# Ternary weights quantised in the MLP half, state operations moved forward, weight remainders in pieces, and the out-projection in two halves

## The edit

Ternary weights: the first matrix, until now made in eight pieces in attention steps 6 to 10 and 12 to 14, is made in four pieces in the MLP half, with its own semaphores, between the GELU remainders. State operations: in the steps whose moments GpSimd makes, `kv_state` is called ahead of the second `q_features`. The low parts of w1 and w2: eight pieces in attention steps 3 to 10 instead of two whole ones behind steps 2 and 3. Out-projection: tiles 0 and 1 stay ahead of the numerators, tiles 2 and 3 come behind numerator tiles 0 and 1, and the residual is halved in the same way. GpSimd's first addition for the MLP half waits for the last key features. The buffers of the first phase stand in another order (left out of the diff, with the semaphores' names).

```diff
--- before.py
+++ after.py
...
@@ -235,7 +236,8 @@
         FIRST, LAST = 5, 11
         SIDE = 300
         HEAD = 6
-        F1_PARTS, F2_PARTS = 8, 4
+        QUARTERS = 4
+        tern_done, below_done = (tern1_done, tern2_done), (below1_done, below2_done)
 
         def last_bank(t):
 
@@ -355,7 +357,7 @@
                 attention_step(i)
 
             sp.wait_ge(s_stored, 16 * (S - 4))
-            sp.wait_ge(w_lo, 2)
+            sp.wait_ge(w_lo, 8)
             sp.dma_start(x_in[:], rows_of(x_dram, 0)).then_inc(s_x, 16)
             sp.dma_start(r_sb[:], rows_of(src_rows, 0)).then_inc(s_res, 16)
             attention_step(S - 2)
@@ -430,10 +432,18 @@
                                         row_out[:].rearrange("p (o d) -> p o d", o=1).broadcast_to([P, T, D]),
                                         ALU.add).then_inc(xb_done, 1)
 
-            def low_part(raw, parts, n):
-
-                pool.wait_ge(w_hi, n + 1)
-                nc.gpsimd.tensor_tensor(parts[1], raw, parts[0].bitcast(F32), ALU.subtract).then_inc(w_lo, 1)
+            def low_piece(k):
+
+                size = C * F // 4
+                part = slice(k % 4 * size, (k % 4 + 1) * size)
+                rows = slice(k % 4 * M // 4, (k % 4 + 1) * M // 4)
+                if k < 4:
+                    raw = w_scaled[:, part]
+                    high, low = (w[:].rearrange("p a b -> p (a b)")[:, part] for w in w1s)
+                else:
+                    raw, high, low = w2_raw[:, rows], w2_hl[:, rows, 0:D], w2_hl[:, rows, D:2 * D]
+                pool.wait_ge(w_hi, k // 4 + 1)
+                nc.gpsimd.tensor_tensor(low, raw, high.bitcast(F32), ALU.subtract).then_inc(w_lo, 1)
 
             def src_moments(j):
 
@@ -465,10 +475,8 @@
             scale(pool, LN_SRC, 1)
             for i in range(S - 2):
                 attention_step(i)
-                if i == 2:
-                    low_part(w_scaled[:], [w[:].rearrange("p a b -> p (a b)") for w in w1s], 0)
-                if i == 3:
-                    low_part(w2_raw[:], [w2_hl[:, :, 0:D], w2_hl[:, :, D:2 * D]], 1)
+                if 3 <= i < 11:
+                    low_piece(i - 3)
             scale(pool, LN_X, 0)
             add_bias(S - 3)
 
@@ -476,6 +484,8 @@
             def mlp_step(i, back, front, ahead):
                 if front:
 
+                    if not back:
+                        pool.wait_ge(kf_done, 2 * S)
                     pool.wait_ge(s_res, 16 * (i + 2))
                     pool.wait_ge(s_x, 16 * (i + 2))
                     nc.gpsimd.tensor_tensor(r_sb[:], r_sb[:], x_in[:], ALU.add).then_inc(r_done, 1)
@@ -772,9 +782,9 @@
                     nc.vector.tensor_tensor(parts[1][:, c], pT[:, c], parts[0][:, c].bitcast(F32),
                                             ALU.subtract).then_inc(done, 1)
 
-            def residual(i):
-
-                for h in range(2):
+            def residual(i, halves=range(2)):
+
+                for h in halves:
                     dve.wait_ge(o_mm, 2 * i + h + 1)
                     if h == 0 and i >= 1:
                         dve.wait_ge(s_stored, 16 * i)
@@ -898,12 +908,15 @@
                     moments_level(0, dve, n, j)
                 elif ahead:
                     moments_level(1, dve, n, j)
+                if by_pool:
+                    kv_state(i)
                 q_features(i, 1)
                 if ahead and not by_pool:
                     moments_level(2, dve, n, j)
                 if spare3:
                     spare3()
-                kv_state(i)
+                if not by_pool:
+                    kv_state(i)
                 if ahead:
                     if not by_pool:
                         moments_level(3, dve, n, j)
@@ -914,24 +927,37 @@
                 else:
                     split(0, x1h_done, x1l_done, x1T)
                 if exists(i, 1):
-                    residual(i - 1)
+                    residual(i - 1, (0,))
                 denominators(i, 0)
                 divide(i, 0)
+                if exists(i, 1):
+                    residual(i - 1, (1,))
                 denominators(i, 1)
 
-            def ternary(n, k, parts):
-
-
-                size = C * F // parts
+            def ternary_parts(n, k):
+
+                size = C * F // QUARTERS
                 raw, q, below = ((f1_raw, fq1, below1), (f2_raw, fq2, below2))[n]
                 raw, q = (x[:].rearrange("p a b -> p (a b)")[:, k * size:(k + 1) * size] for x in (raw, q))
-                if n or k:
-                    dve.wait_ge(tern_done, F1_PARTS * n + k)
-                nc.vector.tensor_scalar(below[:, 0:size], raw, thr_neg[:, n:n + 1], None,
-                                        ALU.is_lt).then_inc(below_done, 1)
-                dve.wait_ge(below_done, F1_PARTS * n + k + 1)
-                nc.vector.scalar_tensor_tensor(out=q, in0=raw, scalar=thr[:, n:n + 1], in1=below[:, 0:size],
-                                               op0=ALU.is_gt, op1=ALU.subtract).then_inc(tern_done, 1)
+                return raw, q, below
+
+            def ternary_below(n, k):
+
+                raw, _, below = ternary_parts(n, k)
+                if k:
+                    dve.wait_ge(tern_done[n], k)
+                nc.vector.tensor_scalar(below[:], raw, thr_neg[:, n:n + 1], None, ALU.is_lt).then_inc(below_done[n], 1)
+
+            def ternary_above(n, k):
+
+                raw, q, below = ternary_parts(n, k)
+                dve.wait_ge(below_done[n], k + 1)
+                nc.vector.scalar_tensor_tensor(out=q, in0=raw, scalar=thr[:, n:n + 1], in1=below[:],
+                                               op0=ALU.is_gt, op1=ALU.subtract).then_inc(tern_done[n], 1)
+
+            def ternary(n, k):
+                ternary_below(n, k)
+                ternary_above(n, k)
 
             def scale_w1(c):
 
@@ -1024,11 +1050,10 @@
                 attention_step(i)
             attention_step(FIRST, None, lambda: abs_total(0), lambda: thresholds(0, FIRST))
             for i in range(FIRST + 1, LAST):
-                attention_step(i, None, lambda: ternary(0, i - FIRST - 1, F1_PARTS))
+                attention_step(i)
             attention_step(LAST, None, lambda: abs_total(1), lambda: thresholds(1, LAST))
-            for i in range(LAST + 1, S - 1):
-                attention_step(i, None, lambda: ternary(0, i - FIRST - 2, F1_PARTS))
-            attention_step(S - 1)
+            for i in range(LAST + 1, S):
+                attention_step(i)
 
 
             def gelu_low(j, m):
@@ -1091,8 +1116,8 @@
                         dve.wait_ge(r2_done, T * j + 2)
                         stats(LN_R, j, r2, (0, 1))
                         if not exists(j, 1):
-                            ternary(1, 1, F2_PARTS)
-                            ternary(1, 2, F2_PARTS)
+                            ternary(1, 1)
+                            ternary(1, 2)
                             split(1, x1h_done, x1l_done, x1T)
                     if t >= 2:
                         dve.wait_ge(r2_done, T * j + t + 1)
@@ -1134,8 +1159,13 @@
                     early = HEAD - 2 if exists(i, 1) else HEAD - 1
                     for m in range(early):
                         gelu_low(i + 1, m)
-                        if m == 2 and not exists(i, 1):
-                            ternary(1, 3, F2_PARTS)
+                        if not exists(i, 1):
+                            if m == 0:
+                                ternary_below(0, 3)
+                            if m == 1:
+                                ternary_above(0, 3)
+                            if m == 2:
+                                ternary(1, 3)
                     if exists(i, 1):
                         split_x2(i)
                     else:
@@ -1217,12 +1247,21 @@
             gelu_low(0, 1)
             split(S - 1, yh_done, yl_done, yT)
             gelu_low(0, 2)
-            for m in range(3, M):
-                gelu_low(0, m)
+            ternary_below(0, 0)
+            gelu_low(0, 3)
+            ternary_above(0, 0)
+            gelu_low(0, 4)
+            ternary_below(0, 1)
+            gelu_low(0, 5)
+            ternary_above(0, 1)
+            gelu_low(0, 6)
+            ternary_below(0, 2)
+            gelu_low(0, 7)
             residual(S - 1)
             x_stats(1)
             mlp_tile(0, 0)
-            ternary(1, 0, F2_PARTS)
+            ternary_above(0, 2)
+            ternary(1, 0)
             mlp_output(0, True)
             mlp_step(0, True, True)
             with dve.Fori(1, S - 2) as i:
@@ -1250,9 +1289,9 @@
                                               stop=n == 2 and c == chunks - 1)
                 return mm
 
-            def out_projection(i, pair0, pair1, ready):
-
-                for t in range(T):
+            def out_projection(i, pair0, pair1, ready, tiles=range(T)):
+
+                for t in tiles:
                     o = (pair0 if t < 2 else pair1)[:, t % 2 * D:(t % 2 + 1) * D]
```

(27 more changed lines are left out.)

## The program it belongs to

```python
attn = linear_attention(layer_norm(src, g1, be1)) @ out_w + out_b    # 16 heads of 16
    # qf = elu(q)+1, kf = elu(k)+1, kv = sum_n kf v, z = sum_n kf
    # y = (qf kv) / max(qf z, 1e-6)
x  = src + attn
x  = x + gelu(layer_norm(x, g2, be2) @ w1 + b1) @ w2 + b2
x  = layernorm(src + x)
Wq = clip(round(W / (mean|W| + 1e-5)), -1, 1)        # ternary, for W1 and W2
x  = layernorm(x + relu(x @ Wq1.T + b1) @ Wq2.T + b2)
```

## Baseline

| | |
|---|---|
| time, median of 3 | 870.83 us (870.79 to 872.38) |
| profiled execution | 872.26 us, its span 870.4 us |
| granted TensorE clock | 0.999 |
| PE busy | 848.4 us, 97% |
| DVE busy | 733.5 us, 84% |
| ACT busy | 525.7 us, 60% |
| POOL busy | 279.9 us, 32% |

### One profiled run, no edit

The page is one execution under the profiler, slowest core; times in us unless marked ns, Lnnn a source line. Parts: engine busy times, 40 slices in busy tenths (PEclk is TensorE's granted clock), DMA queues, the critical chain, the costliest instruction groups (busy, mean ns, idle before and its releaser), DMA issues.

```text
span 870.4 us, 16921 instructions
## 1 busy us (share of the span) xinstructions
PE 848.4 (97%) x5800; PEld 737.7 (85%) x5800; DVE 733.5 (84%) x1773; ACT 525.7 (60%) x933; POOL 279.9 (32%) x280
## 2 busy tenths in 40 slices
PE   6999999999999999999999999999999999999997
PEld 5887887888878888988889898888988889898896
DVE  6889998999987897887878879797887878878776
ACT  3766756666566547484664747657475574845724
POOL 1045332423341514334042341414324153240421
PEclk9999999999999999999999999999999999999999
DMA  9133344243420112224122242322324223152201
GB/s 337 39 130 144 116 145 147 108 160 122 172 96 26 55 67 96 99 72 166 71 100 96 72 141 77 120 96 72 121 70 147 83 86 117 52 169 72 72 26 49
DMA packets 45690, 91.56 MB, mean 105 GB/s; under 512 B 4944, under 2 KB 29392, under 8 KB 45648
## 3 DMA queue, kind: packets, MB, share of 16 engines
q1 hardware_dynamic: 45232, 90.20, 30.0%
q10 hardware_dynamic: 416, 0.80, 0.3%
HBM read 52.71 MB, written 38.27 MB: 105 GB/s over the span
## 4 chain that ended last, share of the span: by engine, by line
PE 80%; DVE 13%; DMA 3%; ACT 2%; issue 1%; SPq 0%; POOLq 0%; POOL 0%; ACTq 0%; DVEq 0%
PE pH L1249 28%; PE pO L1396 14%; PE pO L1437 13%; PE pH L1417 13%; PE pO L1401 7%; DVE kf L793 2%; PE pH L1315 2%; DVE qf L800 1%; PE pT L1315 1%; DMA xhat_blocks<-w_raw 1%; DVE yT_l L772 1%; DVE bn L758 1%; DMA w_raw<-xhat_blocks 1%; PE pT L1239 1%; PE pO L1249 1%
## 5 line engine op out<-in xcount | busy, mean ns | idle before, releaser
L302 POOL TENSOR_TENSOR rstd<-veps,half 128x4 f32<-128x4 f32 x62 | 75.6, 1219 | 411.9 <-DVE veps L295 410.2
L1396 PE MATMUL pO<-w_hl,hT_h 128*128 128x512 f32 x512 | 131.1, 392 | 0.0
L1036 DVE TENSOR_TENSOR hT_l<-pH,hT_h 128x512 fp32r<-128x512 f32 x128 | 86.9, 689 | 52.4 <-ACT hT_h L671 52.3
L666 ACT ACTIVATE pH<-pH,b1c 128x512 f32<-128x512 f32 x128 | 84.7, 662 | 53.2 <-PE pH L1249 45.9
L1396 PEld LDWEIGHTS pO<-w_hl,hT_h 128*128 128x128 f32 x512 | 92.1, 189 | 16.5
L716 ACT ACTIVATE u_sb<-pH,cols 128x512 f32<-128x512 f32 x128 | 86.8, 689 | 24.3 <-PE pH L1417 24.3
L1162 DVE TENSOR_TENSOR uT_l<-u_sb,uT_h 128x512 fp32r<-128x512 f32 x128 | 88.6, 693 | 5.8 <-ACT uT_h L720 1.3
L683 ACT ACTIVATE x1T_h<-x 128x512 fp32r<-128x512 f32 x28 | 16.2, 624 | 113.6 <-DMA x<-x_blocks 113.6
L1249 PE MATMUL pH<-x1T_h,w_h 128*128 128x512 f32 x256 | 79.4, 391 | 0.2 <-DVE x_sb L782 0.2
L1249 PE MATMUL pH<-x1T_h,w_l 128*128 128x512 f32 x256 | 78.9, 389 | 0.0
L671 ACT ACTIVATE hT_h<-pH 128x512 fp32r<-128x512 f32 x128 | 76.5, 598 | 4.0
(11 more groups left out here) (167 smaller groups left out, 1834.4 us busy)
## 6 DMA issues: line engine op xcount, KB each, us to landing
x_blocks<-blocks SPq DMA_DIRECT2D x28, 512.0 KB, 2.7
src_sb<-src_dram SPq DMA_DIRECT2D x16, 512.0 KB, 3.3
x_dram<-x_sb SPq DMA_DIRECT2D x16, 512.0 KB, 2.6
x_in<-x_dram SPq DMA_DIRECT2D x16, 512.0 KB, 3.7
r_sb<-src_dram SPq DMA_DIRECT2D x16, 512.0 KB, 3.3
out_dram<-o_sb SPq DMA_DIRECT2D x15, 512.0 KB, 3.3
x<-x_blocks SPq DMA_DIRECT2D x56, 128.0 KB, 2.9
x_turned<-x_blocks SPq DMA_DIRECT2D x56, 128.0 KB, 3.0
```

The costliest lines, as they stand in the source:

```text
L302: nc.gpsimd.tensor_tensor(rstd[n][:], veps[n][:], half4[:], ALU.pow).then_inc(scale_done[n], 1)
L666: nc.scalar.activation(pH[:, m % 4], pH[:, m % 4], ACT.Gelu, bias=b1c[:, m:m + 1]).then_inc(g_done, 1)
L1036: nc.vector.tensor_tensor(hT[1][:, m], pH[:, m % 4], hT[0][:, m].bitcast(F32), ALU.subtract).then_inc(hl_done, 1)
L1396: return nc.tensor.matmul(pO[:, t % 2], hT[0][:, m, t * P:(t + 1) * P], w2_hl[:, m], start=m == 0, stop=m == M - 1)
```

## On the chip

The edit cost 1.5% of the run time.

The changed kernel takes 884.66 us (median of 4 runs, 883.12 to 885.82), the kernel before 871.58 us beside it (870.79 to 872.38). The ratio is 1.015, with a 95% interval of 1.0134 to 1.0166: slower by 13 us. The profiled execution took 885.2 us, its span is 883.4 us.

A forecast was written before the change was run, and what follows sets the result against it. TensorE was taken to set the pace in the attention steps, waiting for state operands. The terms summed to 870.8 + 13 - 1.5 = 882, put at 881 us for partly hidden waits; range 869 to 886.

The forecast's parts named there:

- TensorE sets the pace in the attention half: Sixteen attention steps: TensorE is busy 27.52 of 30 us; its largest repeated wait, for state operands, is 4.6 us over 12 waits.
- the order of the state operations gives nothing: Attention steps: TensorE asks for state and second query feature before its first numerator, so moving the state ahead gains nothing.
- without the ternary pieces VectorE is ready up to 0.52 us sooner: Attention step: the first query feature can start when its exponential is ready, making VectorE ready at most 0.52 us sooner.
- TensorE stands about 1.4 us and a step grows by 0.9 us: Attention step: wait 1.4 us instead of 0.4, half out-projection of 1.45 us behind it; +1.45 - 0.52 = +0.9 us per step.
- some steps would hide part of the wait: Attention steps: part of the wait may be hidden in some, so the forecast was put at 881 instead of 882 us.
- the short pieces of the weights' low parts give back about 1.5 us: Between 60 and 90 us: eight pieces replacing GpSimd's two long subtractions return most of the extra idle time, 1.5 us.
- the ternary work costs 0 to 1 us at the MLP half's start: MLP half: ternary work fits mostly between the GELU remainders, with 0 to 1 us of new waits at its start.
- The strongest way to the other side: Attention steps: VectorE has operands ready after half the out-projection; 4.6 us of waits and 1.5 us go, 865 us; faster 0.12.
- +13 for the wait: Attention half: +0.9 us per step over fourteen to fifteen steps, about +13 us.

## Afterwards

### Why the prediction was right, and where its terms were off

The main cause of the 13 us: half of the out-projection was taken from in front of TensorE's wait for the state operands and put behind it. With the out-projection and its residual alone made whole again the kernel took 868.32 us instead of 884.66; with the split alone put into the kernel before it took 889.08 instead of 871.19. Point by point:

- That TensorE sets the pace in the attention half, and its wait for the masked state and query features decides: held. This wait went from 4.6 to 19.5 us, while every engine's busy time stayed within 1.5 us.
- That the order of the state operations gives nothing, since TensorE asks for both operands: held within what the runs can tell. With the second query feature alone put ahead of them again, the kernel took 886.12 us (884.07 to 886.67) against 884.66 (883.12 to 885.82).
- That without the ternary pieces VectorE is ready up to 0.52 us sooner: held. In step 13 the last operand was ready 3.56 us after the start of the state product (234.41 to 237.97) instead of 4.02 us (227.34 to 231.36). A step takes 16.68 us with the split alone and 16.26 us with the whole change, 0.4 us less. Once the projection is whole, this wait goes in all but two steps, but the step gains little: the steps 10 to 13 took 15.27 us each, against 15.40 before.
- That TensorE stands about 1.4 us and a step grows by 0.9 us: held. The wait is 1.37 us, and the steps 10 to 13 grew from 15.40 to 16.26 us each (state products at 181.15 and 227.34 before, 185.64 and 234.41 after). That some steps would hide part of the wait, for which the forecast took off about 1 us, did not come about: in all fourteen steps from step 2 on it is 1.24 us or longer.
- That the short pieces of the weights' low parts give back about 1.5 us: about right, by the traces. Before, a kf operation beside GpSimd's 4.6 us subtraction took 2.75 us instead of 0.68 (timeline before):

```profile
63.95 4.61 POOL L436 TENSOR_TENSOR w_l<-w_scaled,w_h 128x2048 fp32r<-128x2048 f32 x1
...
66.36 2.75 DVE L793 SCALAR_TENSOR_TENSOR kf<-ek,k 128x512 f32<-128x512 f32 x1
```

The second subtraction did the same to the kf operation of step 4 (2.74 us). After, all kf operations of these steps take 0.67 to 0.69 us. With the projection whole, TensorE stood for 0.01 us between 60 and 90 us instead of 2.48, and the two steps from step 3 to step 5 took 30.61 us instead of 32.64. The kernel before makes no ternary piece in them, so these 2.0 us belong to the pieces and the new order of the state operations; the two were not run apart. The change also makes GpSimd's first addition for the MLP half wait for the last key features, for which the prediction had no term: before, a kf operation of step 15 took 2.48 us beside such an addition, after 0.68. The Trainium skill, SBUF — State Buffer, "Who interferes with whom", says that a VectorE instruction with two SBUF inputs contends with a GpSimd one that reads SBUF, and that the port pair they share is an exclusive lock. The trace agrees: the kf operation started 2.4 us into the subtraction and ended at 69.11 us, 0.55 us behind the subtraction's end (68.56). The pieces, the freed ternary slots and the new order together brought 871.2 down to 868.3 us, with the loss at the MLP half's start in it.
- That the ternary work costs 0 to 1 us at the MLP half's start, and nothing in the sum: too small, it was 2.0 us (39.11 to 41.13 us, and 41.07 us with the out-projection whole). Of it 1.69 us is one wait for the low part of a GELU output. The prediction placed the pieces between the GELU remainders and did not ask what GpSimd does there: two ternary operations that take 0.48 and 0.74 us alone took 2.02 and 2.75 us beside GpSimd's additions of 2.4 us. The kernel before already had such a meeting (a ternary piece of 0.97 and 2.77 us instead of 0.48 and 0.75), and TensorE did not wait behind it. That the ternary pieces, and not another part of the change, make this loss is read from the trace: with the split alone, and no ternary work moved, the same stretch took 39.11 us as before.
- The clock was not foreseen. In step 14, where VectorE makes its own moments, the wait was 1.99 us; behind it TensorE was granted a clock of 0.57 over 4 us. The first numerators took 1.34 us instead of the 0.91 of step 13 and the half projection 2.68 instead of 1.47, about 1.6 us together. Of the four runs, the two with the higher mean clock (0.999) took 883.12 and 884.12 us, the two with 0.998 and 0.997 took 885.2 and 885.82, so the fall may not come in every run.
- The strongest way to the other side, that VectorE would run far enough ahead to be ready after half a projection: did not come about, since in step 13 the first exponential is ready at 234.70 us, 1.6 us after the end of the first query product (233.13), and VectorE's chain of 3.3 us behind it (to 237.97) is longer than the 2.05 us that TensorE then has left to do (to 236.75).

The attention half grew by 11.3 us and the MLP half's start by 2.0 us. For the attention half the terms of the forecast, +13 for the wait and -1.5 for the pieces, give 11.5 us, or about 10 after the 1 us taken off for hidden waits. That 11.5 is so near to the measured 11.3 is in part luck: the 11.3 hold the 1.6 us of the clock, which no term had, and without them the rest is 9.7 us. The forecast of 881 us was 3.7 us low: about 2.0 us of that lies at the MLP half's start, 0.8 in the kernel before, which took 871.58 us beside the changed one and not 870.83, and about 1 in the attention half. The measured 884.66 us lies in the range of 869 to 886, near its upper end.

### What to carry to other kernels

Work of the engine that sets the pace is worth most in front of its longest wait: before moving some behind the wait, read from the timeline when the engine would now arrive and when the operands are ready; the difference is idle time in every step. Changing the order of two operations on the other engine gives nothing where the wait asks for both. Work moved into another engine's free time has also to be held against what GpSimd does at that time: here two VectorE operations of 0.48 and 0.74 us took 2.02 and 2.75 us beside its additions. And a bank that is read later than before can be a new wait: with three tiles ahead and one behind, TensorE stood up to 1.1 us for the residual's second half, and with both halves of the residual put ahead of the division the time fell from 880.45 to 873.55 us.

### What the runs showed of the hardware

In the changed kernel a wait of 1.99 us of TensorE was followed by 4 us with a granted clock of 0.57. One of 1.83 us, with the split alone in the kernel before, was followed by 2.1 us at 0.65 and 2 us at 0.52. A third, of 1.99 us, with the second query feature ahead of the state operations again, was followed by 2 us at 0.68 and 2 us at 0.50. Thirteen waits of 1.24 to 1.37 us in the changed kernel were followed by no fall, nor were one of 1.81, one of 1.95 and nine of 1.72 to 1.74 us with the split alone. So the length of the wait by itself doesn't decide. The low level is 1.2 GHz: a pair of 256-column products that took 0.39 us in step 13 took 0.63 in the changed kernel's step 14. The Trainium skill, TensorE: Matmul & The Clock Gate, "Part 1: The HAM clock gate (the "warmup" mystery)", names the two levels and says that the engine's recent activity decides between them; the traces agree in that all three falls began behind a wait.
